# One-layer attention and mixture of experts on one core: scores from two-part float32r operands for two heads at a time, with the feed-forward part inside the attention loop

**Profiler page.** How to read it: one execution, slowest core, us unless ns; L and a number is a source line. 1 busy time by engine, 2 the same in 40 slices (tenths; PEclk the granted TensorE clock), 3 DMA queues, 4 the chain that set the end, 5 groups by cost and what they waited for, 6 DMA issues and landing times.

```text
span 881.3 us, 16442 instructions
## 1 busy us (share of the span) xinstructions
PE 840.8 (95%) x4672; PEld 277.0 (31%) x4672; DVE 717.2 (81%) x950; ACT 604.5 (69%) x1165; POOL 141.8 (16%) x431
## 2 busy tenths in 40 slices
PE   4868799999999999999999999999999999999996
PEld 3531133333333333333333333333333333334323
DVE  5979688888888888888888888888888888975887
ACT  1602377778787777787777777777777777777542
POOL 3624411001111111110111111111101111111002
PEclk9985599999999999999999999999999999999998
DMA  9845200000000000000000000000000010100000
GB/s 241 284 133 172 65 1 15 13 11 16 0 26 0 25 0 25 0 25 0 25 0 25 0 25 0 25 0 21 4 13 13 0 52 0 53 1 31 13 24 13
DMA packets 12789, 30.65 MB, mean 35 GB/s; under 512 B 2209, under 2 KB 5537, under 8 KB 12161
## 3 DMA queue, kind: packets, MB, share of 16 engines
q1 hardware_dynamic: 12332, 29.23, 10.9%
q10 hardware_dynamic: 432, 1.13, 0.4%
HBM read 22.13 MB, written 8.22 MB: 34 GB/s over the span
## 4 chain that ended last, share of the span: by engine, by line
PE 88%; DVE 7%; DMA 2%; ACT 1%; issue 1%; POOL 0%; SPq 0%; DVEq 0%; ACTq 0%; POOLq 0%
PE EB L559 28%; PE XB L538 28%; PE MB L498 25%; PE MB L667 3%; PE EB L524 2%; DVE HALFMAX L976 2%; DVE HALFMAX L979 2%; ACT PR L806 1%; DMA k_parts<-PART 1%; PE EB L426 1%; DMA XG<-x 1%; DVE XG L1117 0%; PE MB L646 0%; DVE KP L1021 0%; PE MB L623 0%
## 5 line engine op out<-in xcount | busy, mean ns | idle before, releaser
L806 ACT ACTIVATE PR<-EB 128x512 f32<-128x512 f32 x1024 | 531.8, 603 | 186.1 <-PE EB L559 186.1
L976 DVE TENSOR_REDUCE HALFMAX<-MB 128x1 f32<-128x1024 f32 x256 | 313.4, 1224 | 120.9 <-PE MB L498 120.7
L498 PE MATMUL MB<-KP,QP 96*128 (+1 forms) x1024 | 396.7, 396 | 10.9 <-DMA KP<-k_parts 4.6
L559 PE MATMUL EB<-QP,KP 99*128 (+1 forms) x1024 | 386.9, 384 | 6.0 <-issue 4.2
L979 DVE TENSOR_REDUCE HALFMAX<-MB 128x1 f32<-128x1024 f32 x256 | 311.0, 1215 | 1.0 <-PE MB L498 1.0
L538 PE MATMUL XB<-PR,VS 128*16 128x512 f32 x2048 | 280.8, 599 | 0.1
L559 PEld LDWEIGHTS EB<-QP,KP 99*128 (+1 forms) x1024 | 99.2, 97 | 321.7 <-issue 230.3
L498 PEld LDWEIGHTS MB<-KP,QP 96*128 (+1 forms) x1024 | 98.4, 99 | 111.3 <-DVE HALFMAX L979 16.1
L1240 POOL COPY VS<-VV 128x256 f32 (+1 forms) x64 | 25.4, 400 | 564.4 <-PE XB L538 564.4
L538 PEld LDWEIGHTS XB<-PR,VS 128*16 128x16 f32 x2048 | 42.2, 94 | 84.1 <-issue 83.3
L769 ACT CAST QP<-EB 3x512 f32 (+1 forms) x64 | 36.9, 577 | 14.1 <-PE EB L524 12.5
(11 more groups left out here) (131 smaller groups left out, 287.0 us busy)
## 6 DMA issues: line engine op xcount, KB each, us to landing
QP<-q_parts SPq DMA_DIRECT2D x48, 96.0 KB
attn_sums<-AS SPq DMA_DIRECT2D x15, 256.0 KB, 2.1
KP<-k_parts SPq DMA_DIRECT2D x9, 384.0 KB
KP<-rope SPq DMA_DIRECT2D x4, 512.0 KB, 10.7
KP<-w_up SPq DMA_DIRECT2D x1, 2048.0 KB, 26.7
KP<-w_down SPq DMA_DIRECT2D x1, 2048.0 KB, 31.0
KP<-fills SPq DMA_DIRECT2D x4, 432.0 KB
q_parts<-PART SPq DMA_DIRECT2D x4, 384.0 KB, 13.7
```

Source lines behind the costliest of these rows:

```text
L498: mm = nc.tensor.matmul(MB[:, 2 * h + n, :], lhs, KP[0:MAX_K, (v % NQD) * HPQ + j, (2 * h + n) * CW:(2 * h + n + 1) * CW], start=True, sto ...
L559: nc.tensor.matmul(EB[:, score_bank(s, j), :], KP[0:KROWS, (u % NQD) * HPQ + j, s * P:(s + 1) * P], QP[0:KROWS, u % NQD, j, :], start=True ...
L806: nc.scalar.activation(PR[:, s % 2, j, :], EB[:, score_bank(s, j), :], ACT.Exp, scale=SCALE).then_inc(exp_done, 1)
L976: nc.vector.tensor_reduce(HALFMAX[:, slot, t, 0:1], MB[:, 0:2, :].rearrange("p b n -> p (b n)"), AX.X, ALU.max).then_inc(maxa_read, 1)
```

**Starting point.**

| what | value |
|---|---|
| measured time, median of 3 | 879.48 us (878.37 to 884.38) |
| the profiled execution's own time (its span) | 881.3 us |
| PE busy | 840.8 us, 95% |
| DVE busy | 717.2 us, 81% |
| ACT busy | 604.5 us, 69% |
| POOL busy | 141.8 us, 16% |
| chain that ended last | PE 88%, DVE 7%, DMA 2%, ACT 1%, issue 1% |
| ACT exponential of 128x512 | 1024 times, 603 ns mean |
| ACT copy of the shift rows | 64 times, 577 ns mean |
| DVE final reduction of the maxima of a head | 64 times, 161 ns mean |

**Reference program.**

```python
h = _layernorm(x, axis=-1) * (1 + ca) + sa
# attention
q, k, v = (h @ W.T + b for q, k and v, as 16 heads of 8)
q, k = _rope(q, k)
scores = jnp.einsum('bhnd,bhmd->bhnm', q, k) / jnp.sqrt(jnp.asarray(d, x.dtype))
attn = jax.nn.softmax(scores, axis=-1)
out = jnp.einsum('bhnm,bhmd->bhnd', attn, v)
x = x + ga * (out.transpose(0, 2, 1, 3).reshape(B, N, H * d) @ Wo.T + bo)
# feed-forward
h = _layernorm(x, axis=-1) * (1 + cb) + sb
probs = jax.nn.softmax(h @ gate_w.T, axis=-1)      # the two best experts of a token
x = x + gb * (sum over the token's two experts e of (h @ w_up[e]) @ w_down[e])
```

**Patch.** q and k are split into two float32r values each instead of three bf16 parts. The product of the parts has 4 x 8 = 32 rows, with 1 row more for the maxima and 4 more for the scores. Rows 0 to 63 of the operands hold one head of a pair and rows 64 to 127 the other, and the two heads' products are issued one after the other, each on its half of the rows. A unit is one query chunk with two heads; there are 32 units of 8 steps, and a step has two key tiles of each head, so still four score products, four exponentials and four products with the values. The maxima are made in pieces of 128 queries, 512 keys and two heads, two banks each, and each is reduced by one instruction with 2 x 512 inputs; there are two pieces to a step. A ring of three banks serves the scores, the shift rows and the products of the feed-forward part. DVE copies the shift rows of the odd head, ACT those of the even one.

The first pair of heads does not go through device memory: products with a selection matrix (`pick`) place its rows of q and k on PE, and the loop follows after 20 pieces of maxima. PE has fillers that only produce values which nobody reads (`keep_awake`, `keep_clock`). The feed-forward part of a chunk runs inside the units of the next chunk. Its expert products take rows masked by the selection of experts (POOL makes them) and add all eight experts in one bank; ACT copies the result, and POOL adds it to the residual. Layer norm and routing of these chunks are cut into single instructions between DVE's reductions. The values are read in place, without POOL's copy. The loops are unrolled on all engines. The last chunk's feed-forward part still follows the loop.

```diff
-PARTS = 3
-SPLIT_ROWS = PARTS * PARTS * DH
...
+PROD = 4 * DH
+SHIFT_PARTS = 4
+K_MAXIMA = PROD + 1
+K_SCORE = PROD + SHIFT_PARTS
...
-        KP = sb("KP", [P, H, N], BF16)
-        QP = sb("QP", [P, NQD, HPQ, CW], BF16)
...
+        KR = sb("KR", [P, NP - 2, N], F32R)
+        K0 = sb("K0", [P, 2, N], F32R)
+        QP = sb("QP", [P, NP, CW], F32R)
...
-        def load_k(eng, quad, heads, loaded):
-            src = k_parts[:, quad * HPQ * DH:(quad + 1) * HPQ * DH, :].rearrange("b (d j) n -> d b j n", j=HPQ)[:, :, heads, :]
-            for a in range(PARTS):
-                r = a * PARTS * DH
-                eng.dma_start(KP[r:r + PARTS * DH, quad * HPQ + heads.start:quad * HPQ + heads.stop, :].rearrange("p h n -> p (h n)"),
-                              src.rearrange("d b j n -> d b (j n)")).then_inc(loaded, 16)
-        K_LOADS = 16 * (1 + PARTS)
...
+            def load_k(p, halves=(0, 1)):
+                q = p // 2
+                src = k_parts[:, q * HPQ * DH:(q + 1) * HPQ * DH, :].rearrange("b (d j) n -> d b j n", j=HPQ)
+                for a in halves:
+                    for copy in range(2):
+                        r = HALF * a + 2 * DH * copy
+                        sp.dma_start(keys(p)[r:r + 2 * DH, :].bitcast(F32), src[:, :, 2 * (p % 2) + a, :]).then_inc(k_loaded[p], 16)
...
+            def pick(k):
+                i = SELECTED[k]
+                if k == 0:
+                    pe.wait_ge(pick_made, 4)
+                    pe.wait_ge(bv_out, 1)
+                if k == 1:
+                    pe.wait_ge(raw_out, 2)
+                if k == 2:
+                    pe.wait_ge(q_biased, 1)
+                if k >= 3:
+                    pe.wait_ge(pick_out, k)
+                pe.wait_ge(hi_done, i + 1)
+                pe.wait_ge(lo_done, i + 1)
+                first = 0 if PROJECTIONS[i][1] else 2
+                for part in range(2):
+                    mm = nc.tensor.matmul(pick_bank(k), PICK[:, first + part, :], PART[:, i % SLOTS, part, :],
+                                          start=(part == 0), stop=(part == 1))
+                mm.then_inc(pick_mm, 1)
 
             def fold_expert(e):
 
                 if e == 0:
...
-            def row_max(u, s):
-                ahead = (s + LEAD) // STEPS
-                v, j, t = u + 1 + ahead, (s + LEAD) % STEPS // TPC, (s + LEAD) % TPC
-                i = item_of(u, s)
-                first = isinstance(i, int) and i == 0
-                lhs = QP[0:MAX_K, v % NQD, j, t * P:(t + 1) * P]
-                def half(h):
-                    if not first:
-                        pe.wait_ge(maxb_read if h else maxa_read, i)
-                    for n in range(2):
-                        mm = nc.tensor.matmul(MB[:, 2 * h + n, :], lhs,
-                                              KP[0:MAX_K, (v % NQD) * HPQ + j, (2 * h + n) * CW:(2 * h + n + 1) * CW],
...
+            def keep_clock(bank, products):
+                some = W[:, W_Q:W_Q + CW].bitcast(BF16)[:, 1::2]
+                for _ in range(products):
+                    nc.tensor.matmul(bank, IDB[:, :], some, start=True, stop=True)
...
+            def fill(f):
+                w, i = divmod(f, FILLS)
+                n, t = divmod(i, TPC)
+                p = w % NP
+                if f == 1:
+                    pe.wait_ge(v_done, 1)
+                if w == 0 and t == 0:
+                    pe.wait_ge(pick_out, 2 + n)
+                if w > 0 and i == 0:
+                    pe.wait_ge(q_loaded[p], Q_LOADS * (w // NP + (1 if p else 0)))
+                    if w < NP:
+                        pe.wait_ge(k_loaded[p], K_LOADS)
+                if f >= 2:
+                    pe.wait_ge(max_taken, f - 1)
+                for a in range(2):
+                    at = slice(HALF * a, HALF * a + K_MAXIMA)
+                    mm = nc.tensor.matmul(MB[:, 2 * (f % 2) + a, :], QP[at, p, t * P:(t + 1) * P],
+                                          keys(p)[at, n * CW:(n + 1) * CW], start=True, stop=True)
+                mm.then_inc(max_full, 1)
...
+            def score(v, s, j):
+                e, a = divmod(j, 2)
+                tile = 2 * s + e
+                at = slice(HALF * a, HALF * a + K_SCORE)
+                if s == 0 and j == 0:
+                    pe.wait_ge(ring_taken, ring.place["shift", v] + 1)
+                    pe.wait_ge(odd_shift, v + 1)
+                bank = bank_free(("score", v, s, j))
+                nc.tensor.matmul(bank, keys(v % NP)[at, tile * P:(tile + 1) * P], QP[at, v % NP, :],
+                                 start=True, stop=True).then_inc(ring_full, 1)
...
-            def weigh(u, s):
-                if s == 0:
...
+            def weigh(v, s):
+                q = v % NP // 2
+                if s == 0 and v >= 1:
+                    pe.wait_ge(sums_out, v)
+                pe.wait_ge(ring_taken, ring.place["score", v, s, 3] + 1)
+                if (v, s) == (0, 0):
+                    pe.wait_ge(we_out, 2)
+                for j in range(4):
+                    e, a = divmod(j, 2)
+                    col = (2 * (v % 2) + a) * VW
+                    mm = nc.tensor.matmul(XB[32 * j:32 * j + VW, :], VV[:, q, 2 * s + e, col:col + VW], PR[:, s % 2, j, :],
                                           start=(s == 0), stop=(s == STEPS - 1))
...
-            def score(u, s, j):
...
+            def experts(n):
+                if n == 0:
+                    pe.wait_ge(we_done, 1)
+                pe.wait_ge(hm_done, n + 1)
+                bank = bank_free(("y", n))
+                for e in range(NE):
+                    mm = nc.tensor.matmul(bank[:, 0:P], HM[:, n % TPC, e, :], WE[:, e, :],
+                                          start=(e == 0), stop=(e == NE - 1))
+                mm.then_inc(ring_full, 1)
...
+            def step(v, s):
+                f = FILLS * (v + 1) + 2 * (s + LEAD)
+                if item_at(v, s):
+                    item(*item_at(v, s))
+                if (v, s) != (0, 0):
+                    score(*step_before(v, s), 3)
+                score(v, s, 0)
+                if f < FILLS * UNITS:
+                    fill(f)
+                    fill(f + 1)
+                if item_at(v, s) and item_at(v, s)[0] != "y":
+                    keep_clock(bank_free(("score", v, s, 1)), 1)
+                if v == UNITS - 1:
+                    last_experts(s)
+                elif f >= FILLS * UNITS:
+                    keep_clock(bank_free(("score", v, s, 1)), 2)
+                for j in range(1, 3):
+                    score(v, s, j)
+                if (v, s) != (0, 0):
+                    weigh(*step_before(v, s))
+                else:
+                    for e in range(5, NE):
+                        fold_expert(e)
+            pe.wait_ge(ht_done, NCH)
...
+            def picked(k):
+                i = SELECTED[k]
+                c, is_k = PROJECTIONS[i]
+                act.wait_ge(pick_mm, k + 1)
+                if is_k:
+                    act.wait_ge(ones_set, 3)
+                    nc.scalar.activation(keys(0)[:, c * CW:(c + 1) * CW], pick_bank(k), ACT.Identity,
+                                         bias=ONES[:, :]).then_inc(pick_out, 1)
+                else:
+                    nc.scalar.copy(QP[:, 0, :], pick_bank(k)).then_inc(pick_out, 1)
...
+            def step(v, s):
+                c, r = behind(v)
+                if item_at(v, s):
+                    item(*item_at(v, s))
+                if s == 1 and v >= 1:
+                    save_sums(v - 1)
+                if (v, s) != (0, 0):
+                    exp(*step_before(v, s), 3)
+                if v > 0 or s >= 2:
+                    act.wait_ge(pv_step, STEPS * v + s - 1)
+                for j in range(3):
+                    exp(v, s, j)
+                if (v, s) == (0, 0):
...
-            def row_max(u, s):
-                i = item_of(u, s)
-                t = (s + LEAD) % TPC
-                head = HPQ * (u + 1) + (s + LEAD) // TPC
-                slot = (s + LEAD) // TPC % 2
-                dve.wait_ge(maxa_full, i + 1)
-                nc.vector.tensor_reduce(HALFMAX[:, slot, t, 0:1], MB[:, 0:2, :].rearrange("p b n -> p (b n)"),
-                                        AX.X, ALU.max).then_inc(maxa_read, 1)
-                dve.wait_ge(maxb_full, i + 1)
-                nc.vector.tensor_reduce(HALFMAX[:, slot, t, 1:2], MB[:, 2:4, :].rearrange("p b n -> p (b n)"),
-                                        AX.X, ALU.max).then_inc(maxb_read, 1)
-                if t == TPC - 1:
-                    dve.wait_ge(maxb_read, i + 1)
...
+            def top_of(f):
+                w, i = divmod(f, FILLS)
+                n, t = divmod(i, TPC)
+                dve.wait_ge(max_full, f + 1)
+                nc.vector.tensor_reduce(TOPS[:, w % 2, :, t, n], MB[:, 2 * (f % 2):2 * (f % 2) + 2, :],
+                                        AX.X, ALU.max).then_inc(max_taken, 1)
+            def negmax(w):
```

(181 more changed lines are left out.)

1482 lines of the change are left out of this document (759 added, 723 removed).

**Forecast.** The prediction took DVE to bound the changed loop at 2.55 us a step; 65 us of start, 653 of loop and 28 of tail made 746 us, less 1 us of profile 745 us, 8 times in 10 between 712 and 808 us.

**Outcome.** Change in run time: -8.7%.

The changed kernel took 802.82 us (median of 4, 802.68 to 802.89), against 880.17 us for the kernel before in the same comparison: a ratio of 0.9129, 95% interval 0.9098 to 0.9160, so 8.7% faster. Its profiled execution took 802.89 us and has a span of 801.0 us. Predicted were 745 us, 712 to 808 us.

What follows compares the result with a forecast made beforehand.

Steps and rivals of the forecast that it cites:

- That the loop before was bound by PE: Loop before: eight bf16 products and one group of values need about 2.75 us a step, some 704 of 755 us.
- That the halves overlap: Changed loop: the two heads of a pair run on separate halves of the rows; PE needs about 1.9 us a step.
- a kernel without this overlap: Changed loop: without any overlap of the halves the step stays near 2.75 us, the time near 797 us.
- That float32r streams like bf16: Score and maxima products: eight cost about 0.9 us instead of 1.76 us, an assumption that no row shows.
- the slower way that the forecast feared: Score and maxima products: float32r runs at float32's rate, 0.99 us a concurrent group; step about 4.95 us, time near 1360 us.
- That DVE would end the step: Changed loop: DVE binds with two reductions, 2.36 us together, and small work; 2.55 us a step.
- the queue of three banks: Changed loop: the short queue of two buffers and three banks costs a little more on top of DVE's step.
- The size of the loop: Whole changed loop: 2.55 us a step, 653 us in all.
- The start: Ahead of the loop: 20 pieces of 1.18 us (24 us) follow placement on PE; first exponential at 65 us, before 99.6.
- The tail: Behind the last exponential: the last chunk's feed-forward is as before, 27 to 30 us, taken as 28 us in the sum.
- The 1 us that the forecast took off for the profile: Whole kernel: 1 us of profile subtracted from the sum of 746 us, giving 745 us.
- the milder risk of the forecast: Clock in the loop: at half clock throughout, PE's 1.9 us a step become 3.8 us, the time about 1065 us.

**Why the forecast time was too low, and why the kernel is faster.**

The change made the kernel faster because of two things. It starts its loop earlier: the first exponential comes at 56.0 instead of 99.6 us, 43.6 of the 80.3 us between the two profiled spans. And TensorE multiplies two heads at the same time on the two halves of its rows, which lets a chunk with four heads take 42.8 instead of 46.2 us, 54 us over the loop; part of that, 18 us, was given back in the feed-forward part and at the ends of the loop. With both heads on the same half, so that their products no longer overlapped, an ordinary step (one without feed-forward work or shift rows) took 3.01 instead of 2.59 us at the full clock, longer than the 2.83 us of the kernel before, and the kernel took 1078 us, for 358 us of them at half the clock; at the full clock it would be some 918 us, an estimate from its units of 25.0 instead of 21.4 us.

**That the loop before was bound by PE** was right. Its ordinary step took 2.83 us, of which eight bf16 products at 0.22 us and the group of values at 0.99 us make 2.75 us.

**That the halves overlap** was right. The two products of a pair started 2 to 4 ns apart in the trace. By the Trainium skill ("TensorE: Matmul & The Clock Gate", section "Why this matters for your kernels"), products on distinct row groups run concurrently, with starts at most 4 ns apart; the trace agrees. What the forecast reckoned for a kernel without this overlap, 2.75 us a step and 797 us, was far too low: 3.01 us in the ordinary step, in which PE's starts alone add up to 3.01 us.

**That float32r streams like bf16** was right for the stream but not for the weights. With both heads on the same half, float32r products started 0.23 us apart, so the slower way that the forecast feared, 0.99 us for a group, did not come. But a float32r weight load of 36 rows takes 183 ns against 94 ns in bf16, and wherever it isn't hidden the next product comes 0.1 us later: a pair of score products is followed by the products for the maxima after 0.34 us, and after 0.24 us in bf16. With the operands' upper halves read as bf16 and all else equal, the step fell to 2.40 us and the time to 767.2 us. With the reductions cut to half of the keys, so that PE waited for no maxima, the starts give PE's own part of a step: 0.34 us from the pair of scores to the first maxima, 0.24 and 0.22 us to the next pairs, 0.43 us to the products that weigh the values and 0.98 us for these, 2.2 us together where 1.9 us were reckoned. The 0.43 us hold a weight load that waits for a bank; with short exponentials they are 0.33 us.

**That DVE would end the step** was wrong, and this is the step of the argument that failed, although its number, 2.55 us, came within 0.04 us of the 2.59 us measured. So the number was luck: it was the sum of another engine's times. With the reductions cut from 1.22 to 0.69 us the step stayed at 2.59 us. What ends it is a circle of PE and ACT through the ring of three banks into which the score products go: from the fourth score product of a step to its exponential 0.53 us; from there to the start of the next score product that takes over the same bank, 0.65 us; from that to the values 0.43 us; and the values hold PE for 0.98 us, before the fourth score product of the next step; 2.59 us together. Exponentials over half of the queries (382 instead of 601 ns) shortened the ordinary step to 2.38 and 2.47 us though ACT was busy for only three quarters of the time, and bf16 operands shortened two other links by 0.1 us each and the step to 2.40 us. The forecast had counted the queue of three banks as a little more on top of DVE's time; its links are latencies that follow one another, and their sum was not made.

**The size of the loop** was too small, 653 us against 718.5 us, and this is where the forecast's number went wrong. Ordinary steps make 10 us of the difference (0.04 us x 256). In each of the 32 units the step with the shift rows (the row maxima, transposed on PE and copied into the operands, so that the scores come out with them subtracted) takes 3.15 us and the last one 2.68 us, so 0.65 us more than two ordinary ones: 21 us, where the forecast had put everything of that kind on DVE and inside its 2.55 us. The transposing products, the copy of the shift rows and a filler product whose result nobody reads go through PE's order or the same ring; what each of them costs was not tried. The other 34 us are the feed-forward part and the ends of the loop, for which the forecast had nothing on PE. A step with expert products takes 4.58 instead of 2.59 us:

```profile
365.92 1.05 PE L686 MATMUL XB<-PR,VV 128*16 128x512 f32 x8
366.90 2.05 PE L726 MATMUL EB<-WE,HM 128*128 128x128 f32 x16
368.88 0.51 PE L660 MATMUL EB<-QP,KR 36*128 36x512 f32 x2
```

The float32 products with all eight experts hold PE for 1.98 us, between the values and the next score product, and nothing else in the step gets shorter for it. The third chunk's experts, which stand in the last unit where there are no maxima products, lengthen eight steps from 2.59 to 2.93 us: 2.7 us for a chunk, where the others cost 8.0 us. A chunk's feed-forward adds 12.5 us to the eight units in which it runs whole, 8.0 of them by experts, in the first two chunks. In the kernel before, where it ran under the last two units, the loop lost 16 us over its ordinary units, with 3.5 us of them in the first unit, whose start ran at half clock; now it loses 34 us. By this subtraction, spreading it over the loop was not part of the gain as built; the old place was not tried in the new loop.

**The start** was forecast at 65 us and came at 56.0. When the first pair of heads went through device memory, with the rest unchanged, the first exponential came at 76.4 us and the kernel took 825.2 us instead of 802.8: placing the rows by products on TensorE is worth 20 to 22 us against this way through memory, near half of the gain at the start. Of the 20.4 us, 13.8 lie before the first reduction; in the other 6.6 us later loads and a clock at half for a longer time are not told apart. The rest of the gain fits, by the two traces, with the stage of first maxima. It lasted 50 us before (first reduction at 49.3 us, first exponential at 99.6), with 38 reductions close behind one another, and 33 us after (23.1 and 56.0), with 20. In the changed kernel the reductions no longer fill it: with each reduction 0.53 us shorter the stage still took 30.7 us. What sets it was not tried. The forecast's own terms were 24 us for this stage and so 41 us ahead of it, where 32.9 and 23.1 us were measured: one too short, the other too long. With the start as forecast the time would have been about 812 us, above the stated range of 712 to 808 us; it lay inside the range because one error made up for part of another.

**The tail** was forecast at 28 us and took 26.5 us: the last chunk's feed-forward is as it was. The 1 us that the forecast took off for the profile had the wrong sign: the profiled execution took 802.89 us, 1.9 us more than its span.

**The clock**, the milder risk of the forecast, did not fall in the changed kernel's loop: the granted clock was 1.00 from the first exponential to the last, and 0.50 only from 43.3 to 46.7 us and from 780.6 to 787.4 us. In the kernel before it was 0.50 from 64.3 to 108.7 us, so also over the first 9 us of its loop. It fell to half inside the loop when the heads did not overlap, although PE was recorded as busy nearly all the time.

**What to carry to other kernels.**

When an engine's share falls because its work overlaps, add up the latencies of the circle that the buffers close (last product, exponential, the product that reuses the bank, the group behind it) before naming the next engine's busy time as the bound; shortening one link that belongs to an idle-looking engine tells the two apart. Work that fills gaps costs its full length if it stands in the order of the engine that has none: look for it per step and not in the mean. And a first tile that is placed by the matrix engine instead of through memory needs no save, no load and no issue of each small transfer before the first products, here 13.8 us before the first reduction.

**What the runs showed of the hardware.**

- float32r products of 36 rows by 512 columns started 0.23 us apart when nothing held them, like bf16 ones (0.22 us), but their weight load of 128 columns took 183 to 187 ns instead of 94 ns.
- Weight loads ran during a product on the same rows. In the run with both heads on the same half, a load began 3 ns after the start of the product before, took 184 ns, and the next product followed 0.23 us after the first. The Trainium skill ("TensorE: Matmul & The Clock Gate", section "The mechanism") says in a list item that a weight load overlaps with products in flight only when the row group differs, and a few lines before it that a load into the background weight buffer is pulled ahead too. These records differ from the item as it stands, and for this kernel the measurement decides; whether they are the second case they do not show.
- In the same run the granted clock fell from 1.00 to 0.50 (from 2.4 to 1.2 GHz) three times, at 372.6, 628.6 and 877.8 us, and was full again at 461.4, 714.0 and 1062.1 us. PE was recorded as busy without a break, by modelled ends, in the first two of these stretches and before all three. Each fall came 1 to 4 us after the start of a group of eight products of only 8 columns each, 1.06 us long, which stands behind a group of values (at 371.3, 624.7 and 876.7 us); the kernel has three such groups. The first two ends came 1.5 and 2.6 us after the start of expert products on 128 rows (459.9 and 711.4 us). The first fall:

```profile
340.00:370.00 30.00, 30.00 (x160) 15.12 (x158) 23.58 (x29) 22.06 (x41) 5.17 (x10) 1.00 0.06 18
...
380.00:460.00 80.00, 80.00 (x234) 35.92 (x233) 36.52 (x53) 32.24 (x61) 10.55 (x14) 0.50 0.06 22
```

  The changed kernel passes the same three groups of 8-column products, with its heads on both halves, and keeps the full clock. Why the one falls and the other doesn't stays open.
